# Graph attention with a routed expert layer: expert numbers loaded for 16 tiles at a time, blank slots and weight splitting spread over the steps, the last rows halved by other engines

## The chip, the cores and the metric

The kernel runs on one core of a Trainium2 chip. The metric is the device time of one execution in microseconds (us). Its engines are TensorE (PE; its weight loads PEld), VectorE (DVE), ScalarE (ACT), GpSimd (POOL) and SyncE (SP), which here only issues transfers. ScalarE and GpSimd issue transfers, too. TensorE's clock has two levels, 2.4 GHz (granted clock 1.00) and 1.2 GHz (0.50).

## The reference

The input is x with 64 graphs of 128 nodes and 128 features, and adj with one 128 x 128 matrix for each graph. All is float32.

```python
x = x + gnn(layernorm(x), adj)
x = x + ffn(layernorm(x))

def gnn(n, adj):
    h0 = attention(n, adj > 0, Wq0, bq0, Wk0, bk0, Wv0, bv0)
    x1 = concatenate(n, h0)
    h1 = attention(x1, adj > 0, Wq1, bq1, Wk1, bk1, Wv1, bv1)
    return relu(concatenate(x1, h1) @ Wout + bout)

def ffn(t):
    best_two = top_k(t @ Wg + bg, 2)
    return sum(gelu(t @ W1[e] + b1[e]) @ W2[e] + b2[e] for e in best_two)
```

Attention has four heads of 32. There are 8 experts with 256 hidden units, and each token goes through its best two.

## The kernel before

Everything that TensorE multiplies is split into a 16-bit high part and a 16-bit rest, and a product is three matmuls (high by high, high by rest, rest by high). ScalarE makes the high parts, VectorE the rests.

**First stage.** Two graphs are a unit (32 units), two units a group (16 groups). The loop `steps` (L329) runs 39 steps. In step i an engine goes through the parts of the work in an order written out by hand (L33 to L46), each part with a lag: part p works in step i on unit i - lag. So the queues of the engines are fixed when the program is built, and semaphores alone hold them together. `also` (L332) puts extra work at the start of a given step. The parts of a unit are: its rows normalised (`rows_x`), projections, scores, softmax and sums of layer 0 and layer 1, and `output`. VectorE adds the output to x and takes statistics. With every second unit there follows the routing of a group: GpSimd takes the root (`root_again`, L622), ScalarE normalises (`normalise_again`, L780), GpSimd makes the halves (`halve_normalised`, L639), and SyncE transposes them with four transfers (`turn_normalised`, L462, L470) for TensorE's `gate` (L1274). VectorE picks the best two experts. A pair of experts is a class (28). GpSimd's `book` (L648) gives every token a slot in one of 91 tiles of 128 slots, each tile of one class, and `scatter` (L666) writes its row of 272 words into the tensor `slots` in HBM, four transfers to a group.

Since most tiles are not full, all slots are filled with blank rows before: `blank_slots` (L773) on ScalarE's queue, eight transfers, two at the start of each of steps 2 to 5. The first scatter waits for all eight (L670). At the same places ScalarE makes the high parts of the expert weights (`ffn_weights`, L722), a quarter in each step. GpSimd makes their rests (`low_ffn`, L557) in steps 6 to 9, those of the gate's weights (`low_gate`, L553) in step 4, and splits b2 in three (`split_b2`, L567) in step 5.

**Between the stages.** The last group goes another way, to save time: its normalised rows `xn2` are made by VectorE (`normalise_last`, L975) and transposed by TensorE (`turn_last`, L1267), and its booking is VectorE's (`book_last`, L1002). Its halves, which the scatter needs, are GpSimd's, behind the booking of the group before (L663). After the last scatter the expert numbers of the 91 tiles are read from `slots` into `tab` (L833), and VectorE packs them to bytes in `packed` (L1101), two to a tile.

**Expert stage.** Tile after tile (L1372): SyncE fetches a tile transposed (L481), four tiles ahead in a ring; TensorE's `first` makes 12 matmuls with W1 of the tile's two experts, ScalarE takes gelu (L845), VectorE splits the result (L1107, L1109), TensorE's `second` makes 14 matmuls with b2 and W2, two tiles behind (`BEHIND`), VectorE adds x (L1120), GpSimd scatters the rows into the output (L687). TensorE and ScalarE need the expert numbers in registers, to address weights and biases. `numbers` (L302) loads them, for `PACK` tiles at once:

```python
if i % PACK == 0:
    at = packed[0:1, i:i + PACK, :].rearrange("p a b -> p (a b)")
    _, held["loaded"] = nc.values_load_multi_w_load_instructions(at, engines=[eng], ...)
return held["loaded"][2 * (i % PACK):2 * (i % PACK) + 2]
```

With `PACK` = 4 (L277) this is one load of 8 registers for four tiles, on each of the two engines, 23 times. The engine's queue stands behind a load until it is done; in the profile it is line 307.

Of the kernel before, what the change touches and what calls it, by code (L numbers as in the profile page):

```python
# [16 lines left out]
ALU = mybir.AluOpType  # L17
ACT = mybir.ActivationFunctionType
# [52 lines left out]
def gnn_moe_kernel(nc, x, adj, Wq0, bq0, Wk0, bk0, Wv0, bv0, Wq1, bq1, Wk1, bk1, Wv1, bv1,  # L71
                   Wout, bout, Wg, bg, W1, b1, W2, b2, out):
    B, T, D = x.shape
# [23 lines left out]
    SCATTERS = 8  # L97
    B2_ROWS = 65
    LAST_UNIT, LAST_GROUP = UNITS - 1, GROUPS - 1
    BOOK_STEPS = 14  # L100
# [5 lines left out]
    with ExitStack() as ctx:  # L106
# [153 lines left out]
        st_set, mv_set = sem("st_set"), sem("mv_set")  # L260
        blank_set, blank_in, consts_set = sem("blank_set"), sem("blank_in"), sem("consts_set")
        low_weights, wg_low = sem("low_weights"), sem("wg_low")
# [13 lines left out]
        tab = sb("tab", [1, TILES, 4], I32)  # L276
        PACK = 4  # L277
        packed = sb("packed", [1, -(-TILES // PACK) * PACK, 2], U8)
# [142 lines left out]
        with nc.Block() as block:  # L421
# [70 lines left out]
            def _(pool):  # L492
# [64 lines left out]
                def low_ffn(part):  # L557

                    pool.wait_ge(ffn_hi_set, 9)
                    es = slice(part * (E // 4), (part + 1) * (E // 4))  # L560
# [5 lines left out]

                def split_b2():  # L567


                    pool.wait_ge(ffn_hi_set, 1)  # L570
                    nc.gpsimd.memset(b2_rows[:, :, :], 0.0)
                    nc.gpsimd.tensor_copy(b2_part[0][:, :, :], b2_f[:, :, :]).then_inc(b2_split, 1)
                    pool.wait_ge(b2_split, 1)
                    nc.gpsimd.tensor_tensor(b2_rest[:, :, :], b2_f[:, :, :], b2_part[0][:, :, :],
                                            ALU.subtract).then_inc(b2_split, 1)
                    pool.wait_ge(b2_split, 2)
                    nc.gpsimd.tensor_copy(b2_part[1][:, :, :], b2_rest[:, :, :]).then_inc(b2_split, 1)
                    pool.wait_ge(b2_split, 3)
                    nc.gpsimd.tensor_copy(b2_rows[0:1, :, :], b2_part[0][0:1, :, :]).then_inc(b2_split, 1)
                    pool.wait_ge(b2_split, 4)  # L580
                    nc.gpsimd.tensor_copy(b2_rows[32:33, :, :], b2_part[1][32:33, :, :]).then_inc(b2_split, 1)
                    pool.wait_ge(b2_split, 5)
                    nc.gpsimd.tensor_tensor(b2_rows[64:65, :, :], b2_rest[64:65, :, :], b2_part[1][64:65, :, :],
                                            ALU.subtract).then_inc(b2_split, 1)
                    pool.wait_ge(b2_split, 6)

# [61 lines left out]
                def book(u, r):  # L648
# [13 lines left out]
                    then_book(nc.gpsimd.tensor_tensor(end_at[:, :], end_at[:, :], lift2[:, :], ALU.add))  # L662
                    if j == LAST_GROUP - 1:  # L663
                        halve_normalised(LAST_UNIT, r)

                def scatter(u, r):  # L666
                    j = u // 2
                    pool.wait_ge(slot_set, j + 1)
                    if j == 0:
                        pool.wait_ge(blank_in, 16 * 8)  # L670
                    for b in range(G):
                        if j >= 1:
                            pool.wait_ge(scattered[b], 16 * j)
                        nc.gpsimd.indirect_dma_start(slots[:, :], bass.IndirectOffsetOnAxis(slot[j % 2][:, b:b + 1], 0),  # L674
                                                     pay[j % PAYS][:, b, :], None).then_inc(scattered[b], 16)
# [3 lines left out]
                                   "halves2": lambda u, r: u < LAST_UNIT and halve_normalised(u, r), "book": book, "scatter": scatter},  # L679
                      {1: layer_1_weights, 2: lambda: (constants(), split_bout()), 4: low_gate, 5: split_b2,  # L680
                       **{6 + part: lambda part=part: low_ffn(part) for part in range(4)}})

# [11 lines left out]
            def _(act):  # L694
# [75 lines left out]

                BLANKS = 8

                def blank_slots(part):  # L773
# [3 lines left out]
                                  blank[:, :].unsqueeze(1).broadcast_to([P, tiles.stop - tiles.start, ROW])  # L777
                                  ).then_inc(blank_in, 16)

# [12 lines left out]
                def ranks_out(u, r):  # L792
# [8 lines left out]
                    if j == LAST_GROUP - 1:  # L801
                        act.wait_ge(mv_set, GROUPS)
                        nc.scalar.activation(rt[:, :], mv[LAST_GROUP % 2][:, :, 1], ACT.Sqrt,
                                             bias=eps_c[:, 0:1]).then_inc(std2_set, 1)
                        act.wait_ge(last_fill, 1)
                        act.wait_ge(fill[BANK["gate"]], n("gate", LAST_UNIT - 4) + 1)
# [17 lines left out]
                    UNITS + 2: lambda: nc.scalar.activation(sqrt_warm[:, :], eps_c[:, :], ACT.Sqrt, bias=eps_c[:, 0:1]),  # L824
                    **{2 + part: lambda part=part: (ffn_weights(part), blank_slots(2 * part), blank_slots(2 * part + 1))
                       for part in range(4)},
                })
# [22 lines left out]
            def _(dve):  # L850
# [137 lines left out]

                def low_last():
                    x2 = x2T[LAST_GROUP % 2][:, :, :].rearrange("p (b k) t -> p b k t", k=2)  # L990
                    dve.wait_ge(last_hi, 1)
# [407 lines left out]
```

## Time and profile before

| what | value |
|---|---|
| time before, median of 3 runs | 666.61 us (665.11 to 668.3) |
| profiled execution, its own time | 664.64 us |
| its span | 662.9 us |
| busy: TensorE, weight loads | 532.4 us (80%), 441.1 us (67%) |
| busy: VectorE, ScalarE, GpSimd | 528.4 us (80%), 450.1 us (68%), 431.8 us (65%) |
| mean granted clock | 0.95 |

The span is the time from the first to the last instruction of the profiled execution; its own time, 1.7 us more, is what the clock of the device says, and compares with the runs. Waits and branches, and loads of registers, don't count as busy. "<-issue" behind an idle means that nothing that the profile shows ended it. The name in a row is output <- input; a line of a helper (L352) stands for every place that calls it.

### The profile page before, as it was taken

How to read it: one execution, taken by the hardware profiler on the slowest of the kernel's cores; microseconds unless marked ns; L12 is line 12 of the kernel's file. 1: busy time of each engine (PE TensorE's matmuls, PEld its weight loads, DVE VectorE, ACT ScalarE, POOL GpSimd, SP SyncE). 2: the span in 40 equal slices, each digit the busy share in tenths (PEclk: the TensorE clock that was granted, in tenths of full speed). 3: DMA queues.
4: the chain of work that ended last, by engine and by line, in shares of the span. 5: the costliest groups of instructions: out<-in, count | busy, mean ns of one | idle time of the engine just before them, and what ended most of it. 6: DMA issues, size and time to landing. Idle time of an engine off the chain costs nothing. (4 is left out here: it accounts for less than half of the span.)

```text
span 662.9 us, 22717 instructions
## 1 busy us (share of the span) xinstructions
PE 532.4 (80%) x8307; PEld 441.1 (67%) x8307; DVE 528.4 (80%) x1599; ACT 450.1 (68%) x1397; POOL 431.8 (65%) x852
## 2 busy tenths in 40 slices
PE   3789778999999999999999999863078887888881
PEld 1566666776776777777777777742078887887781
DVE  4789969898898998988988988956256777677771
ACT  3678776877878778788778778752056665666560
POOL 3611948888778787687687687576426566566663
PEclk9989889999999999999999999985579999999996
DMA  8978801111121121111111111110234445554320
GB/s 223 273 257 290 256 11 34 47 56 26 51 60 26 45 59 34 45 49 37 52 34 49 54 27 36 51 17 35 92 82 109 109 114 112 105 115 101 80 61 1
DMA packets 94286, 54.95 MB, mean 83 GB/s; under 512 B 48074, under 2 KB 90477, under 8 KB 94178
## 3 DMA queue, kind: packets, MB, share of 16 engines
q1 hardware_dynamic: 75882, 27.50, 18.3%
q0 software_dynamic: 5984, 13.13, 6.1%
q10 hardware_dynamic: 12312, 12.87, 5.9%
q8 instruction: 69, 1.13, 0.7%
q14 instruction: 39, 0.32, 0.2%
HBM read 17.78 MB, written 27.55 MB: 68 GB/s over the span
## 5 line engine op out<-in xcount | busy, mean ns | idle before, releaser
L767 ACT ACTIVATE pr<-bS,nmax 128x128 f32<-128x128 f32 x512 | 139.0, 381 | 54.5 <-DVE nmax L928 54.5
L687 POOL DMA_INDIRECT out<-ysum,rows x91 | 100.0, 1099 | 79.0 <-DVE ysum L1120 56.9
L928 DVE TENSOR_REDUCE nmax<-bS 128x4 f32<-128x512 f32 x128 | 81.7, 679 | 2.3 <-PE bS L1196 2.2
L1107 DVE CAST staged<-staged 128x512 f16<-128x512 f32 x91 | 42.7, 469 | 44.5 <-ACT staged L845 40.4
L674 POOL DMA_INDIRECT slots<-pay,slot x64 | 64.4, 1006 | 19.0 <-issue 16.9
L1225 PE MATMUL bT<-ident,pr 128*128 128x128 f32 x512 | 69.9, 279 | 7.2 <-ACT pr L767 7.2
L1109 DVE TENSOR_TENSOR staged<-staged 128x512 f16<-128x512 f32 x91 | 63.0, 692 | 3.1
L845 ACT ACTIVATE staged<-bQ,bcols 128x128 f32<-128x128 f32 x124 | 35.5, 368 | 43.8 <-PE bQ L352 43.8
L1225 PEld LDWEIGHTS bT<-ident,pr 128*128 128x128 f32 x512 | 57.6, 143 | 9.4 <-ACT pr L767 9.4
L352 PE MATMUL bQ<-staged,experts 128*128 128x128 f16 x372 | 26.6, 222 | 28.0 <-issue 20.2
L629 POOL TENSOR_SCALAR ve<-mv 128x4 f32<-128x4 f32 x15 | 3.5, 235 | 69.3 <-DVE mv L969 69.3
L845 ACT ACTIVATE staged<-bV,bcols 128x128 f32<-128x128 f32 x120 | 34.3, 368 | 20.9 <-PE bV L352 20.5
L845 ACT ACTIVATE staged<-bO,bcols 128x128 f32<-128x128 f32 x120 | 34.3, 368 | 19.0 <-PE bO L352 18.6
L352 PE MATMUL bV<-wa_hi,xT 128*128 128x128 f16 x256 | 38.5, 225 | 9.7 <-DVE hn L946 9.7
L352 PEld LDWEIGHTS bQ<-staged,experts 128*128 x372 | 22.6, 100 | 29.1 <-issue 29.1
L896 DVE TENSOR_TENSOR pr0T_lo<-bT,pr0T_hi 128x512 f16<-128x512 f32 x64 | 41.0, 679 | 1.2 <-ACT pr0T_hi L735 1.1
L1196 PEld LDWEIGHTS bS<-k1T,q1T 32*128 32x128 f16 x768 | 22.9, 92 | 27.9 <-issue 14.7
L896 DVE TENSOR_TENSOR pr1T_lo<-bT,pr1T_hi 128x512 f16<-128x512 f32 x64 | 41.1, 682 | 0.2 <-ACT pr1T_hi L735 0.2
L1196 PE MATMUL bS<-k1T,q1T 32*128 32x128 f16 x768 | 35.4, 215 | 7.3 <-PE bS L1196 5.5
L1196 PEld LDWEIGHTS bS<-k0T,q0T 32*128 32x128 f16 x768 | 22.8, 93 | 24.7 <-issue 13.6
L1185 PE MATMUL bS<-mask,ident_b 128*128 128x512 bf16 x128 | 38.8, 385 | 0.0
L735 ACT ACTIVATE pr1T_hi<-bT 128x512 f16<-128x512 f32 x64 | 37.3, 671 | 0.8 <-PE bT L1225 0.8
(272 smaller groups left out, 2041.9 us busy)
## 6 DMA issues: line engine op xcount, KB each, us to landing
slots<-blank ACTq DMA_DIRECT2D x5, 1496.0 KB, 6.2
rows<-slots SPq DMA_DIRECT2D x22, 264.0 KB
slots<-blank ACTq DMA_DIRECT2D x3, 1632.0 KB, 11.0
adj<-in_adj SPq DMA_DIRECT2D x32, 128.0 KB, 2.4
xs<-in_x SPq DMA_DIRECT2D x7, 512.0 KB, 6.6
staged<-slots SPq DMA_TRANSPOSE x91
out<-ysum,rows POOLq DMA_INDIRECT x91, 2.4
staged<-in_L_ffn_W SPq DMA_DIRECT2D x1, 1024.0 KB
```

Of the source, the lines that this page charges most:

```text
L352: last = nc.tensor.matmul(dst, a, b, start=(m == 0), stop=(m == len(terms) - 1))
L674: nc.gpsimd.indirect_dma_start(slots[:, :], bass.IndirectOffsetOnAxis(slot[j % 2][:, b:b + 1], 0), pay[j % PAYS][:, b, :], None).then_inc( ...
L687: nc.gpsimd.indirect_dma_start(flat, bass.IndirectOffsetOnAxis(rows[i // SET % SETS][:, i % SET, D:D + 1].bitcast(U32), 0), ysum[k][:, :], ...
L767: last = nc.scalar.activation(pr[l][r][:, j, a, :], bS[j][:, a * T:(a + 1) * T], ACT.Exp, bias=nmax[l][r][:, j, a:a + 1])
L845: last = nc.scalar.activation(hg[i % 2][:, q, :], bH[i % 3][:, q * SLOTS:(q + 1) * SLOTS], ACT.Gelu, bias=bcols_b[:, bass.ds(at + 4 * (6 + ...
L896: nc.vector.tensor_tensor(prT_lo[l][r][:, j, :, :].rearrange("p a b -> p (a b)"), bT[j][:, :], prT_hi[l][r][:, j, :, :].rearrange("p a b - ...
L928: nc.vector.tensor_reduce(nmax[l][r][:, j, :], bS[j][:, :].rearrange("p (a k) -> p a k", k=T), axis=AX.X, op=ALU.max, negate=True).then_in ...
L1107: nc.vector.tensor_copy(hg_hi[i % HIDDEN][:, :, :], hg[i % 2][:, :, :]).then_inc(H_hi, 1)
L1109: nc.vector.tensor_tensor(hg_lo[i % HIDDEN][:, :, :].rearrange("p c t -> p (c t)"), hg[i % 2][:, :, :].rearrange("p c t -> p (c t)"), hg_h ...
L1185: nc.tensor.matmul(bS[j][:, :], ident_b[:, :], mask_b[r][:, :, :].rearrange("p u k -> p (u k)").unsqueeze(1) .broadcast_to([P, 2, TOK]), s ...
L1196: last = nc.tensor.matmul(bS[j][:, a * T:(a + 1) * T], qT[l][r][hs, qh, ts], kT[l][r][hs, kh, ts], start=False, stop=(qh, kh) == (1, 0) an ...
L1225: last = nc.tensor.transpose(bT[j][:, a * T:(a + 1) * T], pr[l][r][:, j, a, :], ident[:, :])
```

## The change

- `PACK` becomes 16: TensorE and ScalarE load the numbers of 16 tiles, 32 registers, at a time.
- The eight blank transfers go out one in every second step, at the start of steps 3, 5, ... 17, and each has a semaphore of its own. A scatter waits for those parts that its group's tokens can reach, by the number of tiles that can be open then.
- ScalarE makes the high parts of the expert weights in steps 4, 8, 12 and 16 (before: 2 to 5), GpSimd the rests in steps 16, 18, 20 and 22 (before: 6 to 9), each part as soon as its own high parts are there. `low_gate` moves from step 4 to 5, and the splitting of b2 from step 5 to steps 4, 5 and 6.
- The halves of the last group are made by ScalarE (high) and VectorE (rest), where GpSimd made them.

Lines of the changed kernel from L99 on are one higher, and later some more.

```diff
+    BLANKS = 8
...
-        blank_set, blank_in, consts_set = sem("blank_set"), sem("blank_in"), sem("consts_set")
+        blank_set, consts_set = sem("blank_set"), sem("consts_set")
+        blank_in = [sem(f"blank_in{k}") for k in range(BLANKS)]
...
-        PACK = 4
+        PACK = 16
...
                 def low_ffn(part):
-                    pool.wait_ge(ffn_hi_set, 9)
+                    pool.wait_ge(ffn_hi_set, 3 + 2 * part)
...
-                def split_b2():
-                    pool.wait_ge(ffn_hi_set, 1)
-                    nc.gpsimd.memset(b2_rows[:, :, :], 0.0)
-                    nc.gpsimd.tensor_copy(b2_part[0][:, :, :], b2_f[:, :, :]).then_inc(b2_split, 1)
-                    pool.wait_ge(b2_split, 1)
...
+                def split_b2(part):
+                    if part == 0:
+                        pool.wait_ge(ffn_in, 64)
+                        nc.gpsimd.memset(b2_rows[:, :, :], 0.0)
+                        nc.gpsimd.tensor_copy(b2_part[0][:, :, :], b2_f[:, :, :]).then_inc(b2_split, 1)
+                    if part == 1:
+                        pool.wait_ge(b2_split, 1)
...
-                    if j == LAST_GROUP - 1:
-                        halve_normalised(LAST_UNIT, r)
...
                 def scatter(u, r):
                     j = u // 2
                     pool.wait_ge(slot_set, j + 1)
-                    if j == 0:
-                        pool.wait_ge(blank_in, 16 * 8)
+                    open_tiles = min(((j + 1) * G * T + CLASSES * (SLOTS - 1)) // SLOTS, TILES)
+                    for part in range(BLANKS):
+                        if part * TILES // BLANKS < open_tiles:
+                            pool.wait_ge(blank_in[part], 16)
...
-                      {1: layer_1_weights, 2: lambda: (constants(), split_bout()), 4: low_gate, 5: split_b2,
-                       **{6 + part: lambda part=part: low_ffn(part) for part in range(4)}})
+                      {1: layer_1_weights, 2: lambda: (constants(), split_bout()), 5: lambda: (low_gate(), split_b2(1)),
+                       4: lambda: split_b2(0), 6: lambda: (split_b2(2), split_b2(3)),
+                       **{16 + 2 * part: lambda part=part: low_ffn(part) for part in range(4)}})
...
-                                  ).then_inc(blank_in, 16)
+                                  ).then_inc(blank_in[part], 16)
...
                                              bias=eps_c[:, 0:1]).then_inc(std2_set, 1)
+                        act.wait_ge(xn2_set, GROUPS)
+                        nc.scalar.activation(pay_part(LAST_GROUP % PAYS, 0), xn2[:, :, :], ACT.Copy).then_inc(hi2_set, 1)
                         act.wait_ge(last_fill, 1)
...
-                    **{2 + part: lambda part=part: (ffn_weights(part), blank_slots(2 * part), blank_slots(2 * part + 1))
-                       for part in range(4)},
+                    **{4 * (part + 1): lambda part=part: ffn_weights(part) for part in range(4)},
+                    **{3 + 2 * part: lambda part=part: blank_slots(part) for part in range(BLANKS)},
...
                 def low_last():
+                    k = LAST_GROUP % PAYS
+                    dve.wait_ge(hi2_set, GROUPS)
+                    nc.vector.tensor_tensor(pay_part(k, 1), xn2[:, :, :], pay_part(k, 0), ALU.subtract).then_inc(lo2_set, 1)
                     x2 = x2T[LAST_GROUP % 2][:, :, :].rearrange("p (b k) t -> p b k t", k=2)
                     dve.wait_ge(last_hi, 1)
```

Where the instructions stand, at the three places that matter here. TensorE in the expert stage, before, around the load for tiles 4 to 7 (ISA rows work out register addresses):

```order
L1360 MATMUL bS<-experts,ones_t 128x128 x2
L1369 MATMUL bS<-experts,staged 128x128 x12
L307 TENSOR_LOAD packed
L1338 ISA x2
L352 MATMUL bV<-staged,experts 128x128 x12
```

and in the changed kernel:

```order
L1370 MATMUL bS<-experts,ones_t 128x128 x2
L1379 MATMUL bS<-experts,staged 128x128 x12
L1348 ISA x2
L354 MATMUL bV<-staged,experts 128x128 x12
L1362 ISA
```

Nothing but the load has gone from between the second matmuls of tile 1 and the first ones of tile 4. One load in the changed kernel serves what four did.

ScalarE at the start of step 5, before (`experts` are the high parts of weights):

```order
L735 ACTIVATE pr0T_hi<-bT 128x512 x2
L728 ACTIVATE experts<-staged 128x2x256
L729 ACTIVATE experts<-staged 128x2x256
L776 DMA slots<-blank 128x11x272
L776 DMA slots<-blank 128x12x272
L743 ACTIVATE xT<-bV 128x256
```

and in the changed kernel:

```order
L742 ACTIVATE pr0T_hi<-bT 128x512 x2
L781 DMA slots<-blank 128x11x272
L750 ACTIVATE xT<-bV 128x256
L774 ACTIVATE pr_1<-bS,nmax_1 128x128 x8
L759 ACTIVATE q0T<-bQ,bcols 128x256
```

One blank transfer stands where there were two and two conversions.

GpSimd at the end of the first stage, before (the `pay` rows from `xn` are the halves of the last group):

```order
L662 TENSOR_TENSOR end_at<-end_at,lift 128x28
L643 CAST pay<-xn 128x4x128
L645 TENSOR_TENSOR pay<-xn,pay 128x4x128
L674 DMA slots<-pay,slot 11648x272 x4
L651 CAST pay<-ab 128x4x2
L674 DMA slots<-pay,slot 11648x272 x4
```

and in the changed kernel:

```order
L668 TENSOR_TENSOR end_at<-end_at,lift 128x28
L680 DMA slots<-pay,slot 11648x272 x4
L657 CAST pay<-ab 128x4x2
L680 DMA slots<-pay,slot 11648x272 x4
L694 DMA out<-ysum,rows 8192x128 x91
```

The two operations on `pay` have left this queue.

## Rows read from the trace of the kernel before

**Rows 1.** Timeline, TensorE, expert stage: start, us, engine; idle in brackets

```profile
497.14 0.83 PE L352 MATMUL bO<-staged,experts 128*128 128x128 f16 x12 [1.23 <-ACT staged L845]
...
500.04 0.83 PE L352 MATMUL bV<-staged,experts 128*128 128x128 f16 x12
...
501.49 0.83 PE L352 MATMUL bO<-staged,experts 128*128 128x128 f16 x12
...
504.42 0.83 PE L352 MATMUL bQ<-staged,experts 128*128 128x128 f16 x12 [1.31 <-ACT staged L845]
```

**Rows 2.** Waits between 486 and 640 us: us in total, times, longest

```profile
PEld bV L352 <- issue: 10.3, 7, 1.7
PEld bQ L352 <- issue: 10.2, 7, 1.6
PEld bO L352 <- issue: 9.9, 7, 1.5
```

**Rows 3.** Line 307, loads of registers: shortest, median, longest in ns

```profile
L307 ACTq TENSOR_LOAD <-packed x23: 1721/1790/1950, 479.2 to 640.6; - x23
L307 PEldq TENSOR_LOAD <-packed x23: 1921/1983/2125, 479.2 to 640.2; - x23
```

**Rows 4.** Timeline, TensorE at the first, fifth and fifteenth gate

```profile
84.76 0.17 PE L352 MATMUL bX<-wg_hi,x2T 128*128 128x8 f16 x1 [3.65 <-issue]
...
190.33 0.18 PE L352 MATMUL bX<-wg_hi,x2T 128*128 128x8 f16 x1
...
444.77 0.19 PE L352 MATMUL bX<-wg_hi,x2T 128*128 128x8 f16 x1 [2.49 <-DMA x2T<-pay]
```

**Rows 5.** Windows: busy by engine, granted clock, DMA share, GB/s

```profile
84.50:87.91 3.41, 3.15 (x47) 2.56 (x48) 1.85 (x18) 0.47 (x1) 0.82 (x1) 0.50 0.03 5
...
483.86:487.27 3.41, 3.41 (x34) 3.28 (x33) 2.65 (x5) 2.69 (x10) 0.00 (x0) 0.50 0.50 118
```

**Rows 6.** Timeline, TensorE's first expert tiles at half clock

```profile
481.62 1.46 PE L352 MATMUL bQ<-staged,experts 128*128 128x128 f16 x12 [18.84 <-issue]
482.87 1.49 PE L352 MATMUL bV<-staged,experts 128*128 128x128 f16 x12
```

**Rows 7.** Timeline, ScalarE at the start of step 2

```profile
34.62 0.21 ACT L727 ACTIVATE wg_hi<-wg_f 128x8 f16<-128x8 f32 x1 [1.76 <-DMA staged<-in_L_ffn_W]
...
35.91 0.38 ACT L743 ACTIVATE xT<-bV 128x256 f16<-128x256 f32 x1
```

**Rows 8.** Timeline, ScalarE at the start of a settled step

```profile
184.29 0.38 ACT L743 ACTIVATE xT<-bV 128x256 f16<-128x256 f32 x1 [0.55 <-PE bV L1148]
```

**Rows 9.** Timeline, GpSimd: a weight rest, a scatter, a settled even step

```profile
84.17 1.16 POOL L562 TENSOR_TENSOR experts<-staged,experts 128x512 bf16<-128x512 f32 x1
...
192.21 1.14 POOL L674 DMA_INDIRECT slots<-pay,slot  x1 [0.17 <-issue]
...
200.02 0.23 POOL L629 TENSOR_SCALAR ve<-mv 128x4 f32<-128x4 f32 x1 [2.87 <-DVE mv L969]
```

**Rows 10.** Waits between 30 and 110 us, GpSimd for the statistics

```profile
POOL ve L629 <- DVE mv L969: 34.7, 2, 25.6
```

**Rows 11.** Timeline, SyncE's four transposes ahead of each of these gates

```profile
70.97 10.50 SPq L470 DMA_TRANSPOSE x2T<-pay  x4
181.88 5.50 SPq L470 DMA_TRANSPOSE x2T<-pay  x4
437.94 5.69 SPq L470 DMA_TRANSPOSE x2T<-pay  x4
```

**Rows 12.** The page's DMA issues: KB each, us to landing

```profile
slots<-blank ACTq DMA_DIRECT2D x5, 1496.0 KB, 6.2
```

**Rows 13.** Timeline, GpSimd at the end of the first stage

```profile
462.16 0.72 POOL L643 CAST pay<-xn 128x512 f16<-128x512 f32 x1
...
464.28 1.11 POOL L674 DMA_INDIRECT slots<-pay,slot  x1 [0.17 <-issue]
```

**Rows 14.** Timeline, VectorE there: the slots that this scatter waits for

```profile
462.75 0.17 DVE L1075 CAST slot<-slot_f 128x4 uint32<-128x4 f32 x1
```

More of the change, by code:

```diff
@@ L565, in low_ffn @@
                                             ALU.subtract).then_inc(low_weights, 1)
-                def split_b2():
-                    pool.wait_ge(ffn_hi_set, 1)
-                    nc.gpsimd.memset(b2_rows[:, :, :], 0.0)
-                    nc.gpsimd.tensor_copy(b2_part[0][:, :, :], b2_f[:, :, :]).then_inc(b2_split, 1)
-                    pool.wait_ge(b2_split, 1)
[L574 to L585, printed above, removed]
@@ new lines, in split_b2 @@
+                def split_b2(part):
[5 more added lines that the diff above has]
+                        pool.wait_ge(b2_split, 1)
+                        nc.gpsimd.tensor_tensor(b2_rest[:, :, :], b2_f[:, :, :], b2_part[0][:, :, :],
+                                                ALU.subtract).then_inc(b2_split, 1)
+                    if part == 2:
+                        pool.wait_ge(b2_split, 2)
+                        nc.gpsimd.tensor_copy(b2_part[1][:, :, :], b2_rest[:, :, :]).then_inc(b2_split, 1)
+                        pool.wait_ge(b2_split, 3)
+                        nc.gpsimd.tensor_copy(b2_rows[0:1, :, :], b2_part[0][0:1, :, :]).then_inc(b2_split, 1)
+                    if part == 3:
+                        pool.wait_ge(b2_split, 4)
+                        nc.gpsimd.tensor_copy(b2_rows[32:33, :, :], b2_part[1][32:33, :, :]).then_inc(b2_split, 1)
+                        pool.wait_ge(b2_split, 5)
+                        nc.gpsimd.tensor_tensor(b2_rows[64:65, :, :], b2_rest[64:65, :, :], b2_part[1][64:65, :, :],
+                                                ALU.subtract).then_inc(b2_split, 1)
+                        pool.wait_ge(b2_split, 6)
@@ L769, in exps @@
                         last.then_inc(S_empty[j], 1)
-                BLANKS = 8
                 def blank_slots(part):
```

## The prediction

> **What bounds the kernel now.** I read the windows first, then the timelines of the two stages, then the waits. The first stage (graph attention with routing) runs to about 445 us, a tail of routing to 476 us, the expert stage from 481.6 us to the end. The reader is to see three things.
>
> In the expert stage TensorE sets the pace. Inside a group of four tiles a tile takes it 501.49 - 500.04 = 1.45 us; a group takes 504.42 - 497.14 = 7.28 us, and 7.28 - 4 x 1.45 = 1.48 us of that comes from an idle ahead of the group's first tile [rows 1]. The waits show 21 such idles, 30.4 us in total, 1.45 us each, ended by nothing but issue [rows 2]: it is the load of registers at line 307, 1.98 us on TensorE and 1.79 us on ScalarE, 23 times on each [rows 3]. The first 0.5 us of it lies beside matmuls that are still queued.
>
> TensorE's clock falls when the engine idles. Behind an idle of 3.65 us [rows 4] the granted clock is 0.50 (1.2 GHz) from 84.50 to 87.91 us, and behind 18.84 us of idle ahead of the expert stage it is 0.50 up to 487.27 us, also over a stretch in which TensorE works all the time [rows 5, 6]. At that level twelve matmuls take 482.87 - 481.62 = 1.25 us [rows 6]; in a tile of 1.45 us twelve of its 26 take 0.67 us. So half clock costs nearly half of the time.
>
> In the first stage there are single stalls in steps 2 and 5. In the tail everything waits for GpSimd.
>
> **Part 1, 16 tiles a load.** TensorE loads ahead of tiles 0, 16, 32, 48, 64 and 80: the 22 loads behind the first become 5. Each now brings 32 values, not 8. Removed: 22 x 1.45 = 31.9 us [rows 2]. What a load of 32 values takes no row shows. Lower bound: as now, 1.98 us. Upper bound: four times that, 7.9 us [rows 3]. I take 0.4 us plus 0.2 us a value, 6.8 us, near the upper bound, because 1.98 us is long for one instruction unless it goes value by value; the split is my estimate. Behind the cover of 0.5 us, 6.3 us of idle are left, 5 times: +31.5 us. The first load stands on the path with nothing to cover it: 6.8 - 2.0 = +4.8 us. ScalarE's load runs beside TensorE's; it begins 0.4 us later, is 0.2 us shorter [rows 3], and ScalarE needs nothing before TensorE's first matmuls (0.83 us [rows 1]) are done: nothing.
>
> The Trainium skill has a price for it: "Runtime: NRT & Kernel Launch", section "Instruction fetch mechanics", says that a register load costs about 200 ns a register even in bulk. By that page 8 registers take 1.6 us and 32 at least 6.4 us, and the loads of rows 3, at 1.8 to 2.0 us, lie a little above it.
>
> The clock comes on top. An idle of 6.3 us lies between the idle of 3.65 us, behind which TensorE worked 87.91 - 84.76 = 3.15 us at half clock, and the long one, behind which it was 487.27 - 481.62 = 5.65 us [rows 4 to 6]. With nearly half of that lost the bounds are 1.5 and 2.7 us; I take 1.9 us, nearer the first, as the idle is. Five times: +9.5 us. Below the bounds lies only that the clock holds, a rival below.
>
> Expert stage: -31.9 + 31.5 + 4.8 + 9.5 = +13.9 us. Over a run of 16 tiles SyncE's loads must keep up with 1.45 us a tile; four tiles stand loaded ahead, so I put nothing down for it.
>
> **Part 2, weight splitting.** In step 2 ScalarE waits 1.76 us for the expert weights and then spends 35.91 - 34.62 = 1.29 us on three conversions, before the copy that TensorE's projections wait for [rows 7]. Both leave step 2. At most this gives 3.05 us, at least 0; I take 2.2 us, since what TensorE does ahead of its projections covers some. The conversions come back in steps 4, 8, 12 and 16: 1.1 us each, against 0.55 us that ScalarE idles at the start of a settled step anyway [rows 8]. It is 0.55 us late then, and as it is busy for 68% of the span it makes most of that up: 0.1 us a step, +0.3 us (0 to 1.6). The rests on GpSimd, 2 x 1.16 us a part, go to the start of steps 16, 18, 20 and 22, where it idles 2.87 us until the statistics come [rows 9]: nothing. Splitting b2 leaves the start of step 5 for steps 4 and 6 in the main, where GpSimd waits 34.7 us for statistics in two waits [rows 10]: nothing, either way. In step 5 low_gate now waits for a conversion of ScalarE's step 4, long done; behind it are only this step's rows.
>
> **Part 3, blanking.** At the first gate TensorE stalls 3.65 us [rows 4]. The four transposes that feed it take 10.50 us to issue, where they take 5.50 us unhindered [rows 11], because two blank transfers start with them. Now one does. The stretch halves: issue ends at 70.97 + 8.0 = 79.0 us. At the fifteenth gate the data came 1.14 us behind the last issue (437.94 + 5.69 = 443.63, the gate at 444.77) [rows 4, 11]. So it comes at 80.1 us, and TensorE at 84.76 - 3.65 = 81.1 us. I take back the whole 3.65 us and 1.2 us of the half clock behind it. But there is one blank in each odd step from 3 to 17 now, and six of these meet the transposes of a later gate. At the fifth gate issue ends at 187.38 us and TensorE comes at 190.33 us [rows 4, 11]; stretched by 2.5 us, and with 1.14 us to the data, that is 191.0 us, 0.7 us late. TensorE is not the only engine on which a step's length hangs, so I take 0.2 us a gate: +1.0 us for six (0 to 13, if the data came 3.3 us behind the issue, as at the first gate). The scatter's waits: a blank lands 6.2 us behind its issue [rows 12] at 184.29 - 0.55 = 183.7 us, the scatter stands at 192.2 us [rows 8, 9]: nothing.
>
> **Part 4, the last halves.** On GpSimd they take 464.28 - 462.16 = 2.1 us with their hand-over [rows 13]. Without them the scatter waits for the slots, ready at 462.92 us [rows 14], and starts about 0.2 us behind: 1.2 us earlier, and all behind it, as GpSimd's eight scatters are the path here. ScalarE's copy lies beside the four transposes of xn2 on TensorE, VectorE's difference beside ScalarE's next copy: nothing.
>
> **Sum.** +13.9 - 2.2 + 0.3 - 3.65 - 1.2 + 1.0 - 1.2 = +7.0 us. On the profiled execution's 664.6 us that is 671.6 us. That execution lies 2.0 us under the median of the runs, 666.6 us; from there it is 673.6. I take the middle, 672.6 us. About 0.5% (3.3 us) is what a measurement of this kernel can tell from no change. The other parts make -7.0 us without the expert stage.
>
> **Rivals.** Times are from the same middle, 665.6 us.
> - *Loading is paid once, not by value* (the other side). If a load of 32 values takes 2.0 us like one of 8, five idles of 1.45 us stand for 22: -24.7 us, the first load costs nothing more and the clock stays up: -24.7 - 7.0 = -31.7 us, 634 us. For it: ScalarE and TensorE bring in the same values in 1.79 and 1.98 us [rows 3], so something beside the values counts. Against it: the length of a load of only 8 values. With L for the load and 8.5 us of clock, 6L - 4.5 - 31.9 + 8.5 - 7.0 = 0: faster wins from L = 5.8 us down. The Trainium skill has a sentence on this side, too: "DMA: Bandwidth & Descriptors", section "Latency and other measured facts", gives such a load a floor of about 600 ns, which the compiler amortises by unrolling four times. Chance 0.15.
> - *Half and half*, 4.4 us a load: first load +2.4, five idles 19.5 - 31.9, clock 5 x 1.5, together -2.5, with the rest -9.5 us: 656 us. For and against as above. Chance 0.12.
> - *By value, but the clock holds*: 13.9 - 9.5 - 7.0 = -2.6 us, 663 us. Against it stands the fall behind 3.65 us [rows 4, 5]. Chance 0.08.
> - *By value, and the blanks hold up each of six gates by 1.5 us*: 8 us more than forecast, 681 us. For it: 3.3 us from last issue to data at the first gate. Against: there the blanks ran on beyond the last issue. Chance 0.10.
> - That the change doesn't load less often is excluded by the order of instructions: 6 loads for 23.
>
> **How the numbers follow.** My forecast has 0.55, and 667 to 681 us of its own (a load of 6.3 to 7.4 us, 1.5 to 2.7 us of clock). Slower by over 0.5%: 0.42 of the forecast and 0.10, 0.52. Within 0.5%: 0.12 and 0.05, 0.17. Faster: 0.01 + 0.15 + 0.12 + 0.03 = 0.31. The range of 654 to 683 us takes in all but the first rival and some of the ends: 0.8.
>
> **What would show it.** Line 309 at 6 to 7 us, 6 times an engine; five idles of some 6 us on TensorE, each with a granted clock of 0.50 behind it; the first expert matmul 4.8 us further behind the table; no idle of 3.65 us at the first gate; step 2 shorter by 2 us; no cast ahead of GpSimd's last eight scatters. It would be wrong if line 309 stays near 2 us, if the clock stays at 1.00, or if gates in steps 7 to 17 stall.

## The result and the profile after

The changed kernel takes 701.0 us (median of 5 runs, 692.1 to 701.3), the kernel before on the same chip 666.1 us (664.5 to 668.3). The ratio is 1.0493 [1.0459, 1.0526]: slower by 34.9 us, where 6 us were forecast, and outside the range. The profiled execution of the changed kernel, 692.1 us (span 690.2 us), is the fastest of its five; the 9 us up to the median stand in no trace. From trace to trace the span grew by 690.2 - 662.9 = 27.3 us, and this is what can be read line by line.

The page, busy time by engine and TensorE's granted clock in 40 slices:

```profile
PE 543.1 (79%) x8307; PEld 455.0 (66%) x8307; DVE 528.4 (77%) x1600; ACT 450.5 (65%) x1398; POOL 432.3 (63%) x850
...
PEclk9899999999989989999999999955698989797987
```

No engine has more work: TensorE's 543.1 us, against 532.4 before, are the same 8307 matmuls at a lower clock. In the last ten slices every second digit is 8 or 7. Line 309 (307 before) has the loads of registers (shortest, median, longest in ns):

```profile
L309 ACTq TENSOR_LOAD <-packed x6: 6814/7021/7133, 482.3 to 649.1; - x6
L309 PEldq TENSOR_LOAD <-packed x6: 7627/7766/8136, 482.3 to 648.7; - x6
```

A load of 32 values takes 7.77 us on TensorE, 3.9 times that of 8 [rows 3]. The timeline of TensorE around the second load (start, length, idle in brackets):

```profile
490.35 1.46 PE L354 MATMUL bQ<-staged,experts 128*128 128x128 f16 x12 [23.87 <-issue]
...
512.33 0.83 PE L354 MATMUL bO<-staged,experts 128*128 128x128 f16 x12
...
513.78 0.83 PE L354 MATMUL bQ<-staged,experts 128*128 128x128 f16 x12
...
522.55 1.44 PE L354 MATMUL bV<-staged,experts 128*128 128x128 f16 x12 [7.15 <-issue]
525.28 1.38 PE L354 MATMUL bO<-staged,experts 128*128 128x128 f16 x12
```

The first expert matmul starts at 490.35 us, not at 481.62 [rows 6]. Inside a run of 16 a tile still takes 1.45 us; over the load it takes 522.55 - 513.78 = 8.77 us, and the tile behind it 2.73 us, since the clock is down. The waits from 495 to 672 us (total, times, longest) and two windows (PE, PEld, DVE, ACT, POOL busy; granted clock; DMA share; GB/s):

```profile
PEld bV L354 <- issue: 14.8, 2, 7.6
...
PEld bO L354 <- issue: 14.2, 2, 7.2
...
PEld bQ L354 <- issue: 7.2, 1, 7.2
...
PEld bV L354 <- DMA staged<-slots: 2.0, 3, 0.8
```

```profile
519.58:526.41 6.83, 3.86 (x37) 3.89 (x38) 1.18 (x3) 1.14 (x4) 0.00 (x0) 0.50 0.08 19
...
188.48:195.31 6.83, 6.02 (x66) 5.28 (x67) 4.12 (x23) 3.98 (x12) 4.46 (x5) 0.50 0.31 104
```

Five idles of 7.2 us in the mean, 36.2 us in all, stand for the 21 of 1.45 us, 30.4 us [rows 2]; behind each of the five the granted clock is 0.50 for 6.83 or 10.24 us. The second window begins in the stall ahead of the gate at 189.29 us, below.

In the first stage, gates on TensorE:

```profile
80.34 0.18 PE L354 MATMUL bX<-wg_hi,x2T 128*128 128x8 f16 x1
...
161.54 0.19 PE L354 MATMUL bX<-wg_hi,x2T 128*128 128x8 f16 x1 [1.83 <-DMA x2T<-pay]
...
189.29 0.19 PE L354 MATMUL bX<-wg_hi,x2T 128*128 128x8 f16 x1 [2.00 <-DMA x2T<-pay]
...
244.38 0.19 PE L354 MATMUL bX<-wg_hi,x2T 128*128 128x8 f16 x1 [2.22 <-DMA x2T<-pay]
```

The first gate doesn't stall any more (before: 3.65 us [rows 4]), but five later ones do: these three and those at 134.95 (0.94 us) and 217.08 us (0.62 us). SyncE's queue has the four transposes ahead of the gates at 189.29 and at 271.26 us, and the page the blanks (KB each, us to landing):

```profile
178.78 8.59 SPq L472 DMA_TRANSPOSE x2T<-pay  x4
...
262.80 5.72 SPq L472 DMA_TRANSPOSE x2T<-pay  x4
```

```profile
slots<-blank ACTq DMA_DIRECT2D x5, 1496.0 KB, 7.9
...
slots<-blank ACTq DMA_DIRECT2D x3, 1632.0 KB, 8.7
```

ScalarE issues a blank at 179.12 us, just as the transposes begin: their issue takes 8.59 us instead of 5.50 [rows 11]. Past the last blank (234.01 us) it is 5.72 us, and no gate stalls up to the fourteenth; the fifteenth stalls 2.97 us, where it stalled 2.49 us before [rows 4].

Where the 27.3 us come from, by the starts of TensorE's transposition of x, one in each step, and by the tiles' starts:

| stretch | before, us | after, us | difference |
|---|---|---|---|
| step 2 | 14.18 | 11.82 | -2.4 |
| step 4 | 13.96 | 16.59 | +2.6 |
| step 5 | 17.61 | 12.63 | -5.0 |
| step 6 | 14.41 | 16.19 | +1.8 |
| steps 7 to 18 | 155.05 | 162.57 | +7.5 |
| the rest of the first stage | | | -0.9 |
| last unit to first expert matmul | 66.3 | 71.4 | +5.1 |
| first expert matmul to last tile | 163.9 | 182.2 | +18.3 |
| behind it | 17.3 | 17.6 | +0.3 |

### The profile page after: what moved, and what is told of

The parts are those of the page before. It is cut to its first block and busy times, and to the rows that moved or that the text cites. A ratio compares the mean times of both kernels' runs of the same rounds, so it can differ in the third digit from the quotient of the medians.

```text
span 690.2 us, 22725 instructions
## 1 busy us (share of the span) xinstructions
PE 543.1 (79%) x8307; PEld 455.0 (66%) x8307; DVE 528.4 (77%) x1600; ACT 450.5 (65%) x1398; POOL 432.3 (63%) x850
## 5 line engine op out<-in xcount | busy, mean ns | idle before, releaser
L694 POOL DMA_INDIRECT out<-ysum,rows x91 | 102.4, 1126 | 100.4 <-DVE ysum L1130 80.0
L1117 DVE CAST staged<-staged 128x512 f16<-128x512 f32 x91 | 40.0, 439 | 69.8 <-ACT staged L852 63.4
L1235 PEld LDWEIGHTS bT<-ident,pr 128*128 128x128 f32 x512 | 57.7, 144 | 10.2 <-ACT pr L774 10.1
L354 PE MATMUL bQ<-staged,experts 128*128 128x128 f16 x372 | 27.9, 229 | 31.9 <-issue 30.9
L354 PE MATMUL bV<-staged,experts 128*128 128x128 f16 x360 | 27.6, 232 | 16.0 <-issue 14.6
L354 PE MATMUL bO<-staged,experts 128*128 128x128 f16 x360 | 28.1, 234 | 13.9 <-issue 13.9
```

The source lines that it names most:

```text
L354: last = nc.tensor.matmul(dst, a, b, start=(m == 0), stop=(m == len(terms) - 1))
L694: nc.gpsimd.indirect_dma_start(flat, bass.IndirectOffsetOnAxis(rows[i // SET % SETS][:, i % SET, D:D + 1].bitcast(U32), 0), ysum[k][:, :], ...
L1117: nc.vector.tensor_copy(hg_hi[i % HIDDEN][:, :, :], hg[i % 2][:, :, :]).then_inc(H_hi, 1)
L1235: last = nc.tensor.transpose(bT[j][:, a * T:(a + 1) * T], pr[l][r][:, j, a, :], ident[:, :])
```

## The experiments

Each was timed against the kernel before on the same chip, in 3 rounds (b2 and the last halves alone in 5). The chips differ from experiment to experiment, so the ratios compare, and the times only within one chip. "Before" and "changed" name the kernel that the edit is made in. First the change was cut in two.

**Loading alone.** Before, with `PACK = 16`:

```diff
-        PACK = 4
+        PACK = 16
```

> The kernel before with PACK at 16 and nothing else. Theory, loading is paid by value (7.77 us for 32, 1.98 us for 8) and the idle pulls the clock down: +5.7 us for the first load, expert stage 182 us instead of 164 us: 24 us more than before, 688 to 692 us. Rival, most of the 18 us in the expert stage comes with the rest of the change: less than +15 us.

Measured: 690.7 us against 663.6, ratio 1.0406 [1.038, 1.0432], +27.2 us. Its loads take 7.76 us, and its first stage has the steps of before (7 to 18: 155.03 us). **All but the loading.** Changed, with `PACK = 4`:

> The changed kernel with PACK back at 4. Theory, the loads carry most of the loss: line 309 at 2.0 us 23 times, the expert stage from first matmul to last tile back at 164 us (182 us in the changed kernel), granted clock 1.00 through it, the first load 5.7 us shorter. 24 us less than the changed kernel: 668 to 677 us, so still 2 to 9 us above the kernel before. Rival, the blanks and the moved work carry it: above 685 us.

Measured: 668.3 us, 1.0086 [1.0062, 1.011], +4.8 us; steps 7 to 18 take 164.4 us, the expert tiles 162.6 us. The two sum to 32.0 us, of 34.9. So the loading is most of the loss, and the rest, forecast at -7.0 us, costs 4.8.

**How a load goes by its size.** Before, with `PACK` at 8, 2 and 1 (as above).

> The kernel before with PACK at 8 (16 values a load, 12 loads an engine). Theory, a load takes 0.05 us plus 0.24 us a value and 0.5 us of it is covered: line 307 at 3.9 us, 11 idles of about 3.4 us behind the first load, and the clock falls behind each: +1.9 us for the first, +5 us for the idles, +11 to +16 us for the clock: 681 to 687 us. Rival, the clock holds at idles of 3.4 us: 669 to 672 us.

> The kernel before with PACK at 2 (4 values a load, 46 loads). Theory by value: line 307 at 1.0 us, 45 idles of 0.5 us: 22 us where 32 us were, first load 1 us shorter: 10 to 11 us faster than before, 652 to 654 us. Rival, another engine or SyncE's transposes (1.3 to 1.6 us a tile) take over the pace: 3 to 7 us faster. Rival, a load has a fixed part after all: no gain or a loss.

> The kernel before with PACK at 1 (2 values a load, 91 loads). Theory by value: line 307 at 0.5 us, wholly beside queued matmuls, a tile at 1.45 us throughout: 30 to 34 us faster than before, 630 to 634 us. Rival, SyncE's transposes set the pace at about 1.55 us a tile, with stalls of TensorE ended by them: 18 to 25 us faster. Rival, a fixed part or a lead that TensorE's queue doesn't regain within a tile: under 10 us faster.

| PACK | loads | one on TensorE, us | loads x length | ratio to before | first to last tile, us |
|---|---|---|---|---|---|
| 1 | 91 | 0.522 | 47.5 | 0.9747 [0.9706, 0.9787] | 150.9 |
| 2 | 46 | 1.042 | 47.9 | 0.9843 [0.9809, 0.9876] | 152.3 |
| 4 | 23 | 1.983 | 45.6 | 1 | 163.9 |
| 8 | 12 | 3.894 | 46.7 | 1.0291 [1.0249, 1.0334] | 182.8 |
| 16 | 6 | 7.76 | 46.6 | 1.0406 [1.038, 1.0432] | 186.6 |

The runs with 8 and 2 came out as the theory by value had them (683.4 and 653.2 us, beside 663.6). All five lengths lie within 0.1 us of 0.04 + 0.24 us a value. The price is by value alone: the sum over all loads is the same 46 to 48 us whatever `PACK` is, so packing saves nothing, and each load has only its own 0.5 us of queued matmuls to hide in: the idles over 1.04, 1.98, 3.9 and 7.77 us of load are 0.5, 1.45, 3.4 and 7.2 us. By that 91 loads can hide 45 us, 6 loads 3 us. That rules out both rivals in which a long load is cheap. With `PACK = 8` the gaps over a load are 4.7 to 5.1 us, idles of some 3.4 us, and behind nine of the eleven the clock is 0.50 for 3.41 us. With `PACK = 2` (gaps of 1.93 us) there is no half clock between 486 and 638 us.

`PACK = 1` gave 15.5 us, neither the 30 of the theory nor the 18 to 25 of its rival: nearly every load is hidden, and yet a tile takes 1.68 us in the mean (150.9 us by 90). Line 307 and the waits of that kernel from 470 to 625 us:

```profile
L307 ACTq TENSOR_LOAD <-packed x91: 467/474/666, 480.2 to 631.6; - x91
L307 PEldq TENSOR_LOAD <-packed x91: 517/522/705, 480.2 to 631.2; - x91
```

```profile
PEld bV L352 <- DMA staged<-slots: 6.6, 7, 2.2
...
PEld bO L352 <- DMA staged<-slots: 4.2, 5, 1.5
...
PEld bQ L352 <- DMA staged<-slots: 3.1, 5, 1.1
```

What ends the idles now is SyncE's transposed fetch of a tile, 13.9 us in all, where the waits of before have no such row for TensorE. (The waits of TensorE with `PACK = 2` have none either.) **Is it the ring's depth, or SyncE's rate?** The best version (below) with a ring of eight tiles, and the same with `PACK = 2`:

```diff
-        LOADS, HIDDEN, SET, SETS, BEHIND = 4, 4, 4, 3, 2
+        LOADS, HIDDEN, SET, SETS, BEHIND = 8, 4, 4, 3, 2
```

> The kernel of the run with PACK 1, even blanks and b2 in step 4, with eight tiles loaded ahead instead of four. Theory, single slow transposes (2 us) find no slack in a ring of four: TensorE's idles ended by the tile's transfer go from about 11 us to 2 us, 6 to 10 us faster than with four: 631 to 635 us. Rival, SyncE's rate of 1.5 us a tile is the bound whatever the ring: under 3 us.

> As the run before, with PACK 2. Theory, 45 idles of 0.5 us stay and nothing else: the expert stage from first matmul to last tile at 150 to 152 us, 640 to 643 us. Rival, with SyncE the bound, PACK 2 is no slower than PACK 1.

Measured: 645.7 us, 0.9677 [0.9604, 0.975], and 646.3 us, 0.9722 [0.9655, 0.979], against 0.9647 [0.961, 0.9683] with four: no gain of the deeper ring that can be told (on this chip the kernel before ran from 660.2 to 669.6 us in ten of its runs). The waits with eight tiles and `PACK = 1`, same stretch:

```profile
PEld bQ L354 <- DMA staged<-slots: 4.0, 6, 1.0
PEld bO L354 <- DMA staged<-slots: 3.1, 3, 1.6
PEld bV L354 <- DMA staged<-slots: 3.0, 6, 0.9
```

10.1 us still. SyncE's queue in this kernel (start, time until the last of the group is issued):

```profile
495.64 0.46 SPq L489 DMA_DIRECT2D rows<-slots  x1
496.14 5.74 SPq L483 DMA_TRANSPOSE staged<-slots  x4
502.05 0.47 SPq L489 DMA_DIRECT2D rows<-slots  x1
502.56 5.97 SPq L483 DMA_TRANSPOSE staged<-slots  x4
508.69 0.47 SPq L489 DMA_DIRECT2D rows<-slots  x1
```

It works almost without a gap (four gaps over 0.2 us in the whole stage, 1.6 us in all): four transposed fetches in 5.0 to 6.7 us and the rows of four tiles in 0.37 to 1.36 us, 502.05 - 495.64 = 6.41 us and 6.64 us for four tiles here, (613.31 - 476.37) / 84 = 1.63 us a tile from the second of these row transfers to the last. TensorE took 145.5 / 90 = 1.62 us a tile in this trace. So with `PACK = 1` SyncE's rate of issue is the bound, and a deeper ring doesn't move it. Why a fetch takes SyncE that long, and whether the transfers behind it hold it, isn't shown; putting `rows` on another queue was not tried.

With `PACK = 2` it is not the bound. TensorE's waits of that kernel, ring of eight, 480 to 625 us:

```profile
PEld bV L354 <- issue: 7.1, 15, 0.5
PEld bO L354 <- issue: 6.6, 14, 0.6
PEld bQ L354 <- issue: 6.2, 14, 0.5
```

These are the 0.5 us that stand open over each load; no idle is ended by a fetch. The stage takes 153.0 us from first to last tile (152.3 us with four), where `PACK = 1` takes 145.5 us (148.6 us). So the traces go with the theory of that run (150 to 152 us) and against its rival, that `PACK = 2` is no slower; the times, 646.3 and 645.7 us, can't tell.

**The blanks.** Before, with the change's blanks alone (the weights' conversions stay in steps 2 to 5; each blank has its semaphore and the scatter its waits, as in the change):

```diff
-                    **{2 + part: lambda part=part: (ffn_weights(part), blank_slots(2 * part), blank_slots(2 * part + 1))
-                       for part in range(4)},
+                    **{i: lambda i=i: (i < 6 and ffn_weights(i - 2), i % 2 and blank_slots(i // 2 - 1))
+                       for i in (2, 3, 4, 5, 7, 9, 11, 13, 15, 17)},
```

> The kernel before with the blank schedule of the change alone (one in each odd step from 3 to 17, a semaphore each). Theory, one blank beside four transposes costs a gate 0.6 to 2.2 us where there was no slack and the clock falls behind some: step 5 shorter by 4 to 5 us, steps 7 to 18 longer by 5 to 9 us, in all -1 to +6 us against before. Rival, the blanks are harmless and the gates stall for another reason: 4 us faster than before or better.

Measured: 667.8 us against 663.6, 1.0065 [1.0046, 1.0083], +4.2 us. Steps 7 to 18 take 166.87 us (+11.8, where 5 to 9 were expected), step 5 3.7 us less. In this kernel all six gates that meet a blank stall, by 0.77 to 2.63 us, and behind each the clock falls to 0.50. And changed, with the blanks at the start of the even steps 2 to 16, where no group's transposes start:

```diff
-                    **{pieces + 1: lambda: layer_norm_root(act, 2)},
...
-                    **{4 * (part + 1): lambda part=part: ffn_weights(part) for part in range(4)},
-                    **{3 + 2 * part: lambda part=part: blank_slots(part) for part in range(BLANKS)},
+                    **{i: lambda i=i: (i == pieces + 1 and layer_norm_root(act, 2), i % 4 == 0 and ffn_weights(i // 4 - 1),
+                                       blank_slots(i // 2 - 1)) for i in range(2, 17, 2)},
```

> The changed kernel with the eight blank transfers at the start of the even steps 2 to 16 instead of the odd steps 3 to 17. Theory, the transposes ahead of a gate are slowed by the blank issued with them: the gates of steps 9 to 17 stall by under 0.3 us each (0.6 to 2.2 us in the changed kernel), no half clock between 110 and 260 us, the time from step 7 to step 19 back at 155 us (162.6 us), 6 to 10 us less in all. Rival, the stalls come from GpSimd's moved rests or ScalarE's conversions in steps 8, 12 and 16: no less than 3 us below the changed kernel.

Measured: 684.7 us against 663.6, 1.0321 [1.0303, 1.034]. Steps 7 to 18 are back at 155.04 us, and no half clock is left between 110 and 260 us. SyncE's queue and ScalarE's, of this kernel:

```profile
176.43 6.21 SPq L472 DMA_TRANSPOSE x2T<-pay  x4
```

```profile
138.22 0.38 ACTq L781 DMA_DIRECT2D slots<-blank  x1
```

In the changed kernel a blank went out at 151.56 us, among the transposes that begin at 151.20; here it goes at 138.22, 12.5 us ahead of them (150.73). The same eight transfers cost 7.5 us or nothing, by the step in which they start. The ratio fell by 1.7 points, 11 us, more than those 7.5; the rest may be step 6 (below) and the spread from run to run.

**b2.** In step 4 the trace after shows this, VectorE, GpSimd and TensorE:

```profile
68.05 2.02 DVE L374 SCALAR_TENSOR_TENSOR sbb<-sa 128x48 f32<-128x48 f32 x1
```

```profile
67.88 2.12 POOL L578 TENSOR_TENSOR b_rest<-b_f,b_part 65x1024 f32<-65x1024 f32 x1
```

```profile
72.05 0.40 PE L1206 MATMUL bS<-k1T,q1T 32*128 32x128 f16 x8 [3.57 <-DVE k1T L921]
```

GpSimd's part 1 of b2 runs from 67.88 to 70.00 us. A 128x48 operation of VectorE, 0.21 us in the kernel before, starts at 68.05 and ends at 70.07 us; q1T and k1T stand behind it, and TensorE waits 3.57 us. Changed, with that part moved ahead by a step:

```diff
-                      {1: layer_1_weights, 2: lambda: (constants(), split_bout()), 5: lambda: (low_gate(), split_b2(1)),
-                       4: lambda: split_b2(0), 6: lambda: (split_b2(2), split_b2(3)),
+                      {1: layer_1_weights, 2: lambda: (constants(), split_bout()), 5: low_gate,
+                       4: lambda: (split_b2(0), split_b2(1)), 6: lambda: (split_b2(2), split_b2(3)),
```

> The changed kernel with one edit: the second part of b2's splitting in step 4 instead of step 5. In the changed kernel VectorE's layer norm operation of 48 columns took 2.02 us while GpSimd's 2.12 us operation on b2 ran. Theory, VectorE is held by it: that operation back at 0.2 to 0.6 us, TensorE's idle of 3.57 us in step 4 at 1.6 us or less, step 4 from 16.59 to 14 to 14.6 us, 2 to 4 us less in all. Rival, the layer norm sums themselves in this place cost it: step 4 stays at 16 us or more.

Its VectorE and TensorE at the same place:

```profile
68.38 0.51 DVE L374 SCALAR_TENSOR_TENSOR sbb<-sa 128x48 f32<-128x48 f32 x1
```

```profile
70.57 0.40 PE L1206 MATMUL bS<-k1T,q1T 32*128 32x128 f16 x8 [1.76 <-DVE k1T L921]
```

Step 4 takes 14.47 us, not 16.59 (before: 13.96). The time, 696.8 us at 1.0465 [1.0403, 1.0528], can't tell 2 us from the changed kernel's ratio; the trace can.

**The last halves.** Before, with these alone moved to ScalarE and VectorE, as in the change, 5 rounds:

> The kernel before with the halves of the last group made by ScalarE and VectorE and nothing else. Theory: GpSimd's scatter in the tail starts behind the slots of the group before, 1.2 us earlier, and the rest with it: 1.0 to 1.5 us faster than before (662.1 to 662.6 us beside 663.6), within what can be told from no change. Rival: VectorE's added operation of 0.7 us delays those slots and nothing is gained.

Measured: 663.7 us, 0.9984 [0.9928, 1.0041]: nothing that can be told. VectorE's slots and GpSimd's first scatter of the tail in this kernel:

```profile
463.27 0.17 DVE L1078 CAST slot<-slot_f 128x4 uint32<-128x4 f32 x1
```

```profile
462.77 0.27 POOL L662 TENSOR_TENSOR end_at<-end_at,lift 128x28 f32<-128x28 f32 x1
464.23 1.11 POOL L672 DMA_INDIRECT slots<-pay,slot  x1 [1.19 <-issue]
```

The scatter starts at 464.23, before at 464.28 us [rows 13]. It starts 464.23 - 463.27 = 0.96 us behind the start of the slots' cast, 0.8 us behind its end. So it does in the changed kernel (466.48 and 467.44 us), and so it did at the group before this one in the kernel before (445.37 and 446.32 us). At this group the halves had covered that time.

**The best of both.** Changed, with `PACK = 1`, the blanks in even steps and b2's part in step 4, the edits as above:

> The changed kernel with three edits: PACK at 1, blanks at the start of the even steps 2 to 16, and the second part of b2's splitting in step 4, not 5, so that no long GpSimd operation runs beside VectorE's layer norm sums in step 4. Theory: step 4 back from 16.4 us to 14 us or less and no half clock behind it, gates without stalls, and all of the gain of PACK 1: 8 to 12 us faster than PACK 1 alone on the kernel before, 620 to 625 us. Rival, step 4's 16.4 us has another cause than GpSimd's operation: 2 to 4 us less of it.

Measured: 640.9 us against 663.6, 0.9647 [0.961, 0.9683]: 22.7 us faster than before and 7.2 us faster than `PACK = 1` alone (648.1 us, same chip), which is what the change's other parts are worth once they stand in the right step. Expected were 620 to 625 us, 8 to 12 us faster than `PACK = 1` alone. The expectation counted on tiles of 1.45 us; they take 148.6 / 90 = 1.65 us, for the fetches. One half clock is left in the first stage, from 133.85 to 137.27 us, with no idle of TensorE's matmuls over 0.4 us in the 11 us ahead of it; its cause is open.

## Why the prediction was wrong

**The sign of the loading was right, its size was not.** The sum had +13.9 us for the expert stage; alone it measured +27.2 us. The step that failed first is "I take 0.4 us plus 0.2 us a value, 6.8 us". It gave 0.4 us to a fixed part that doesn't exist: 1.98 us for 8 values is 0.25 us a value, and four times that, the upper bound, was the measure (7.77 us). The prediction's argument for a fixed part, under its first rival, was that ScalarE takes 1.79 us for the same values; in the runs ScalarE simply has a lower price a value (0.474 us for 2, 1.79 for 8, 7.02 for 32). So the first load cost +5.8 us (forecast 4.8) and five gaps of 7.1 to 7.6 us above 1.45 came to 36.4 us (31.5), while 22 shorter ones of 32.3 us went (31.9). The Trainium skill ("Runtime: NRT & Kernel Launch", section "Instruction fetch mechanics") with its 200 ns a register named the right law; the trace has 0.24. Its other sentence ("DMA: Bandwidth & Descriptors", section "Latency and other measured facts"), a floor of 600 ns that unrolling amortises, does not hold here: 2 values take 0.52 us, and there is nothing to amortise.

**The clock.** That it would fall behind each long idle was right: 6.83 or 10.24 us at half clock, five times. In the trace after, the tiles behind the loads lost 10.8 us (forecast 9.5).

**"SyncE's loads must keep up ... so I put nothing down for it"** failed: tiles of 1.96 to 2.24 us inside the runs of 16, idles ended by the fetch, 3.4 us in the trace after. SyncE needs some 1.6 us a tile (measured with `PACK = 1`); a group of four with its load took 7.28 us and gave it that, a run of 16 at 1.45 us does not. In the three other traces with `PACK` at 16 the tiles took 186.3 to 186.9 us, 4.1 to 4.7 us more than in this one, also by such tiles. This may be part of the 9 us between the profiled execution and the median; it isn't shown.

**Step 2 and the first gate were right in kind.** Step 2: -2.4 us (forecast -2.2). That the numbers meet is partly luck. ScalarE's wait for the expert weights, 1.76 us in the trace of before, is 0.44 to 2.13 us in the six other traces that have the conversions in step 2, and the step takes 12.2 to 15.5 us in them; without the conversions it takes 11.8 us in six of seven traces. The first gate doesn't stall, step 5: -5.0 (forecast -3.65 - 1.2 = -4.85). With the blanks alone it is -3.7, so some of it came with the conversions and the work on b2 that left the start of this step; how much of each isn't shown.

**"0.2 us a gate: +1.0 us for six" was the second large miss:** +7.5 us in steps 7 to 18. Transposes issued beside a blank take 7.98 to 8.61 us for four, 2.2 to 3.1 us longer than before, near the 2.5 us reckoned. But the 0.7 us late at the fifth gate was itself too short: it stalled 2.00 us, since the issue took 8.59 us, not 8.0, and the data came 189.29 - (178.78 + 8.59) = 1.9 us behind it, not 1.14. And it was then taken down to 0.2 us a gate, since other engines set the step's length. The gates stalled 0.6 to 2.2 us, and behind three of them the clock fell to 0.50 (161.18, 188.48 and 243.10 us), a term the sum didn't have here although it had it at the first gate. The sign turned with it: reckoned were 4.85 us gained at one gate against 1.0 us lost, and 7.5 us were lost at five. In the three other traces with the blanks in odd steps the loss is larger, 9.1 to 11.8 us, and the second gate stalls there, too (0.8 to 1.0 us).

**"Splitting b2 ... nothing, either way"** failed by +2.6 us in step 4, of which 2.1 us went when that part stood a step earlier. The forecast looked for who waits for GpSimd, and nobody did; it did not ask whom GpSimd hinders. A VectorE operation of 0.21 us stood still for the 2 us of GpSimd's. The Trainium skill ("SBUF — State Buffer", section "SBUF: two separate sides") says that the two share a pair of ports as an exclusive lock: whoever starts first holds it for a whole instruction, and a VectorE operation with two SBUF inputs is blocked by a GpSimd operation that reads SBUF. Both are such operations, and the trace agrees: 68.05 to 70.07 us here, 67.88 to 70.00 us there. It should have been read as a rival.

**Step 6** is 1.8 us longer. The granted clock is 0.50 from 96.32 to 99.74 us there, with no idle of TensorE's matmuls over 0.4 us in the 6 us ahead of it. In the kernel with even blanks the clock holds in this step, and it takes 15.08 us, 0.7 more than before (15.0 to 15.1 us in the five other traces that have b2's last parts in this step, too); 1.1 us go with the clock, then. Why it fell, and where the 0.7 us come from, stays open.

**The last halves** were to bring -1.2 us and brought 0.05 us in their own run, 0.4 us if the 0.36 us by which its trace was late at the group before are taken off. The step that failed is "starts about 0.2 us behind" the slots: 0.8 us stand between them, hidden until then by the halves. The slots themselves came some 0.2 us later; GpSimd's copy in its booking took 0.66 us beside VectorE's new difference, not 0.21, but whether that is the reason isn't shown.

**The conversions** of steps 8, 12 and 16 and the rests of steps 16 to 22 cost nothing that shows: with even blanks steps 7 to 18 are those of before to 0.01 us.

**The chances.** "Slower" had 0.52 and was the forecast's side. The range ended at 683 us since each unknown was taken singly; the forecast's rival for the gates (8 us more) happened together with the upper bound of the load, and the case with both, with 7.5 - 1.0 us (gates), 5.9 us (loads), 3.4 us (fetches) and 2.6 us (step 4) on top of the sum, stood nowhere.

## What to carry to other kernels

Before packing an instruction's work, ask for its fixed part: the same size on two engines doesn't give one, a second size on the same engine does. If the price is by item, many short ones can hide behind queued work where few long ones stand open and pull the clock down with them. A transfer that nobody waits for still has a place: put it in a step in which no transfer that somebody waits for is in flight, and price each collision with the clock behind it. And for an operation moved on GpSimd look at what VectorE does at that moment, not only at who waits for its result.

## What the runs showed of the hardware

- A load of registers takes 0.24 to 0.26 us a value on TensorE and 0.22 to 0.25 us on ScalarE, from 2 to 32 values, with no fixed part over 0.05 us.
- Idles on TensorE of 7.2 us were followed by a granted clock of 0.50 for 6.83 or 10.24 us (5 of 5 in each of four traces), of 3.4 us for 3.41 us (9 of 11), and at gates beside a blank of 1.5 to 2.6 us for 3.41 or 6.83 us (12 of 12 in four traces). Stalls of 0.6 to 1.0 us at gates were followed by it in 7 of 11 cases. Single idles of 2.0 us of TensorE's matmuls, ended by a tile's fetch with `PACK = 1`, were followed by it for 3.41 us (3 of 3 in two traces). The idles of 0.5 and 1.45 us over the short loads never were. Half clocks with no such idle ahead of them occur, too (96.33 us in the changed kernel, 133.85 us in the best one).
- Four transposes of HBM rows take 5.0 to 6.5 us to issue alone and 7.5 to 8.6 us beside one transfer of 1.5 or 1.6 MB that another engine issued within 0.4 us behind their start.
- A VectorE operation that takes 0.21 us took 2.02 us beside a GpSimd operation of 2.12 us that had started 0.17 us earlier; both read SBUF alone.
- An indirect scatter of GpSimd started 0.95 to 0.96 us behind the start of the cast that it waits for (0.8 us behind its end) at the thirteenth to fifteenth group in all traces, wherever GpSimd's own work had ended before. A scatter that stood behind other work of GpSimd started 0.17 us behind that.
- SyncE issues a transposed fetch of a tile in 1.25 us in the median, but 12 to 20 of 91 in a trace take over 1.6 us, up to 2.9 us.
